# Expert tiles of 128 slots, a search on the raw logits, and a last stage without loops

**Profile.** How to read it: one execution, slowest core, us unless ns; L and a number is a source line. 1 busy time by engine, 2 the same in 40 slices (tenths; PEclk the granted TensorE clock), 3 DMA queues, 4 the chain that set the end, 5 groups by cost and what they waited for, 6 DMA issues and landing times. The chain is left out here.

```text
span 1570.0 us, 23042 instructions
## 1 busy us (share of the span) xinstructions
PE 1095.8 (70%) x6992; PEld 807.8 (51%) x6992; DVE 1177.0 (75%) x2160; ACT 492.6 (31%) x991; POOL 611.9 (39%) x512
## 2 busy tenths in 40 slices
PE   4516554455307978987578988898978898556665
PEld 3415554344203867876146656665656565344444
DVE  6588997944683788887788786777776877477777
ACT  2426665110045432322013232333232333122221
POOL 0010000009700247775661706070706070877775
PEclk9857888567658998999799999999999999888887
DMA  9015555998233004444235554555554555266664
GB/s 345 21 57 216 213 193 173 289 330 306 83 107 121 1 15 151 170 167 149 90 104 165 163 165 141 164 175 167 151 164 141 164 172 173 91 191 196 200 194 143
DMA packets 254749, 251.98 MB, mean 160 GB/s; under 512 B 19520, under 2 KB 239040, under 8 KB 252608
## 3 DMA queue, kind: packets, MB, share of 16 engines
q1 hardware_dynamic: 207008, 182.87, 37.1%
q10 hardware_dynamic: 35360, 34.35, 7.2%
q0 software_dynamic: 12288, 33.57, 6.8%
HBM read 145.60 MB, written 105.12 MB: 160 GB/s over the span
## 5 line engine op out<-in xcount | busy, mean ns | idle before, releaser
L1716 POOL TENSOR_TENSOR j_acc<-j_acc,j_pr 128x1024 f32<-128x1024 f32 x80 | 189.3, 2366 | 20.8 <-DVEq L1788 9.9
L1582 PE MATMUL j_hp<-j_xT,j_wa 128*128 128x256 f32 x768 | 183.8, 383 | 0.0
L1582 PEld LDWEIGHTS j_hp<-j_xT,j_wa 128*128 128x128 f32 x768 | 147.7, 193 | 27.8 <-issue 8.1
L1889 POOL DMA_INDIRECT m_gt<-slots_out,m_ix x128 | 127.5, 996 | 56.3 <-issue 31.0
L1716 POOL TENSOR_TENSOR j_acc<-j_pr 128x1024 f32<-128x1024 f32 x8 | 18.8, 2352 | 329.1 <-DVEq L1788 329.1
L1104 POOL DMA_INDIRECT slots_in<-g_xr,SIDX x108 | 120.8, 1119 | 38.3 <-issue 32.0
L1607 PE MATMUL j_slot<-K,j_sh 128*128 128x512 f32 x224 | 117.0, 641 | 21.4 <-DVE j_prod L1749 12.0
L1757 DVE TENSOR_REDUCE j_sc<-j_prod 128x32 f32<-128x1024 f32 x104 | 127.7, 1228 | 3.6
L1607 PE MATMUL j_slot<-V,j_sh 128*128 128x512 f32 x224 | 114.1, 624 | 21.2 <-DVE j_pr L1780 16.0
L1656 ACT COPY j_ob<-j_op 128x512 f32<-128x512 f32 x96 | 56.3, 586 | 216.5 <-PE j_op L1594 216.4
L590 PE MATMUL c_vtp<-ident,c_v 128*128 128x128 f32 x256 | 44.6, 347 | 105.1 <-DVE c_v L517 105.1
(11 more groups left out here) (305 smaller groups left out, 2469.5 us busy)
## 6 DMA issues: line engine op xcount, KB each, us to landing
slots_in<-zero SPq DMA_DIRECT2D x24, 1024.0 KB, 5.3
j_xs<-slots_in SPq DMA_DIRECT2D x96, 256.0 KB, 3.2
j_wa<-in_L_ffn_W_dram SPq DMA_DIRECT2D x192, 128.0 KB, 2.7
slots_out<-j_ob ACTq DMA_DIRECT2D x96, 256.0 KB, 2.6
v_powers<-c_v SPq DMA_DIRECT2D x16, 1024.0 KB, 4.0
e_table<-padded_taps SPq DMA_DIRECT2D x32, 512.0 KB, 7.3
e_table<-v_powers SPq DMA_DIRECT2D x32, 512.0 KB, 6.1
j_wb<-in_L_ffn_W_dram SPq DMA_DIRECT2D x96, 128.0 KB, 3.0
```

The lines of the kernel that those rows point to most:

```text
L1582: last = pe.matmul(hp[b][:, i, :], WA[b][:, i, d, :], xT[b][:, d, :], start=(d == 0), stop=(d == KD - 1))
L1716: pool.tensor_tensor(dst, first[:], PR[n % NPR][:], ALU.add).then_inc(folded, 1)
L1889: pool.indirect_dma_start(gt[b][:, n, :], None, o_dram, bass.IndirectOffsetOnAxis(ix[b][:, n:n + 1], 0)).then_inc(got[b], 16)
```

**Starting point.**

| what the profile shows | before |
| --- | --- |
| median time | 1579.62 us |
| profiled execution, its span | 1571.74 us, 1570.0 us |
| busy over the span: PE, DVE, ACT, POOL | 1095.8, 1177.0, 492.6, 611.9 us |
| 620 to 740 us (120 us): PE, DVE, POOL busy; DMA share | 104.76, 97.19, 89.25 us; 0.46 |
| 760 to 800 us (40 us): PE, DVE busy | 22.74, 37.76 us |
| 870 to 1370 us (500 us): PE, DVE, POOL busy; clock; DMA share | 429.85, 373.11, 197.79 us; 0.97; 0.53 |
| 1400 to 1570 us (170 us): PE, DVE, POOL busy; DMA share | 109.41, 129.35, 113.35 us; 0.63 |
| transposes of expert rows (L1570), 384 records | 58.7 us busy |
| moved rows of V (L1607), 224 records | 114.1 us busy |
| weights W1 and W3 by DMA (j_wa), 192 issues of 128 KB | 2.7 us to landing |

**Task.**

```python
xn = layernorm(x)
s = xn + ripple(xn)      # 8 heads: 13 offsets back (0, 1, 2, 4, ..., 2048), a convolution of 7 taps, linear attention; then @ Wo
scores = softmax(xn @ Wg)                       # 32 experts
weights, indices = top_k(scores, 4)
C = 4 * T * 4 // 32                             # at most 2048 pairs for each expert
for e in range(32):                             # tokens whose choice is e, at most C
    out = (silu(xg @ W1[e]) * (xg @ W3[e])) @ W2[e] * w
    y = y.at[tok].add(out)
g = silu(y + shared_swiglu(xn))
x = x + s * g
```

**Modification.**

- The slots are now padded to tiles of 128, not 256, for each expert: 160 tiles, worked on as 80 groups of two tiles, each tile with weights of its own expert. The products with W1 and W3 become 8 of 128 columns for a group instead of 4 of 256; a group loads six weight blocks of 128 KB instead of three. The table of steps begins at 17 and not at 52. The slot buffer has 20 MB, and 20 blocks of 1 MB are cleared instead of 24.
- Routing: the four largest are searched in the logits as they stand in PSUM, by halves, with the exponentials moved behind the slot numbers. The one-hot rows of all four choices are built once and kept; the running sums over tiles and over experts are scans instead of five doubling steps each. The counts are multiplied after the 6th projection instead of the 21st.
- ScalarE, not GpSimd, makes the second copy of V. All 32 tiles are scattered in the first stage, none in the next.
- The last stage is written out, without loops. Indices go straight to the gather instead of by a copy; the minimum moves from DVE to ACT (as a Relu), and the addition of the normed rows moves from DVE to PE (a product with the identity).

The diff, cut to its core:

```diff
-NGR = T * TOPK // GT + NE
-SLOTS = NGR * GT
+NTL = T * TOPK // P + NE
+NGR = NTL // 2
+SLOTS = NTL * P
...
-SENT_EARLY = 27
+CLEARS = SLOTS // 1024
...
+                pool.wait_ge(routed, 1)
                 for j in range(NJ):
-                    pool.wait_ge(v_taken, j + 1)
-                    pool.tensor_copy(V[:, :, j, :], by_head(vs[j % 2][:])).then_inc(v_copied, 1)
-
-                pool.wait_ge(routed, 1)
-                for j in range(SENT_EARLY):
                     pool.wait_ge(row_in[j % RING], 16 * (j // RING) + 16)
...
-                last.then_inc(lg_ready, 1)
+                    if i in (TURNS // 2, TURNS):
+                        last.then_inc(lg_ready, 1)
...
                         act.wait_ge(vt_ready, j - 1)
-                    act.copy(vs[b][:], qvp[b][:, D:2 * D]).then_inc(v_taken, 1)
+                    act.copy(vs[b][:], qvp[b][:, D:2 * D]).then_inc(vs_ready, 1)
+                    act.copy(V[:, :, j, :], by_head(qvp[b][:, D:2 * D])).then_inc(v_taken, 1)
...
-                    if j == 4:
+                    if j == EXP_AFTER:
                         act.wait_ge(shifted, 1)
-                        act.activation(E[:], E[:], ACT.Exp).then_inc(exped, 1)
+                        act.activation(E, E, ACT.Exp).then_inc(exped, 1)
+                        act.activation(W4, W4, ACT.Exp).then_inc(exped, 1)
                 keep_turned(NJ - 1)
...
+                    own = range(n * NJ // 2, (n + 1) * NJ // 2)
+                    ve.wait_ge(lg_ready, n + 1)
+                    for j in own:
+                        ve.max(M8[:, j, :], lg[n][:, j % (NJ // 2), :])
+                    ve.drain()
+                    for j in own:
+                        ve.max_index(I8[:, j, :], M8[:, j, :], lg[n][:, j % (NJ // 2), :])
...
+                tt(OH, over_choices(ie[:].unsqueeze(1).to_broadcast([P, NJ, NE])),
+                   IF[:, :, 0:TOPK].rearrange("p j n -> p n j").unsqueeze(3).to_broadcast([P, TOPK, NJ, NE]), ALU.is_equal)
+                a3 = by_expert(A).rearrange("p e j -> p j e")
+                tt(a3, OH[:, 0, :, :], OH[:, 1, :, :], ALU.add)
+                for n in range(2, TOPK):
+                    tt(a3, a3, OH[:, n, :, :], ALU.add)
...
+                link(ve.tensor_tensor_scan(B, FRESH, A, 0.0, ALU.mult, ALU.add))
+                link(ve.tensor_copy(sa[:], by_expert(B)[:, :, NJ - 1]))
                 ve.sem_inc(tot_ready, 1)
+                tt(B, B, A, ALU.subtract)
...
+                tt(by_expert(B), by_expert(B), over_tokens(ng[:]), ALU.add)
+                tt(by_expert(A), by_expert(B), over_tokens(sa[:]), ALU.is_ge)
+
+                link(ve.scalar_tensor_tensor(SL.rearrange("p j e -> p e j"), by_expert(A), 4.0 * SLOTS, by_expert(B),
+                                             ALU.mult, ALU.add))
+                tt(OH, OH, over_choices(SL), ALU.mult)
+                link(ve.tensor_reduce(POS[:].rearrange("p j n -> p n j"), OH, AX_X, ALU.add))
...
-    START, END = 52.0, elapsed(STEPS * NH - 1)
+    START, END = 17.0, elapsed(STEPS * NH - 1)
...
-        WA = [k.sb(f"j_wa{b}", [P, 2, KD, HM]) for b in range(2)]
-        WB = [k.sb(f"j_wb{r}", [P, D]) for r in range(RING)]
+        WA = [k.sb(f"j_wa{b}", [P, 2, 2, KD, HM]) for b in range(2)]
+        WB = [k.sb(f"j_wb{r}", [P, 2, D]) for r in range(RING)]
...
-                    for i, w in enumerate((w1, w3)):
-                        sp.dma_start(WA[b][:, i, :, :], w[bass.ds(e, 1)].rearrange("e (k p) n -> p (e k) n", p=P)
-                                     ).then_inc(wa_in[b], 16)
+                    for t in range(2):
+                        for i, w in enumerate((w1, w3)):
+                            sp.dma_start(WA[b][:, t, i, :, :], w[bass.ds(e[t], 1)].rearrange("e (k p) n -> p (e k) n", p=P)
+                                         ).then_inc(wa_in[b], 16)
                     if first < 1:
 
                         sp.wait_ge(o_ready, g - RING + 1)
-                    sp.dma_start(WB[r][:], w2[bass.ds(e, 1)].rearrange("e p n -> p (e n)")).then_inc(wb_in[r], 16)
-
-                for n, j in enumerate(range(SENT_EARLY, NJ)):
-                    if n >= RING:
-
-                        sp.wait_ge(sent[n % RING], 16 * TOPK * (n // RING))
-                    sp.dma_start(xr[n % RING], token_rows(xn1_dram, j)).then_inc(row_in[n % RING], 16)
...
                     for i in range(2):
-                        for d in range(KD):
-                            last = pe.matmul(hp[b][:, i, :], WA[b][:, i, d, :], xT[b][:, d, :],
-                                             start=(d == 0), stop=(d == KD - 1))
+                        for t in range(2):
+                            own = slice(t * P, (t + 1) * P)
+                            for d in range(KD):
+                                last = pe.matmul(hp[b][:, i, own], WA[b][:, t, i, d, :], xT[b][:, d, own],
+                                                 start=(d == 0), stop=(d == KD - 1))
...
-                def step(j, b, first):
-                    if not first:
-                        pool.wait_ge(got[b], 4 * TOPK * (j - b))
-                        pool.sem_inc(waited, 1)
-
+                for j in range(NJ):
+                    b = j % RING
+                    if j >= RING:
+
+                        pool.wait_ge(got[b], 16 * TOPK * (j // RING))
                         pool.wait_ge(f_ready, j - RING + 1)
-                        pool.sem_inc(waited, 1)
-                    pool.tensor_copy(ix[b][:], GIDX[:, bass.ds(j, 1), :].rearrange("p a n -> p (a n)")
-                                     ).then_inc(ix_ready, 1)
-                    pool.wait_ge(ix_ready, j + 1)
-                    pool.sem_inc(waited, 1)
                     for n in range(TOPK):
                         pool.indirect_dma_start(gt[b][:, n, :], None, o_dram,
-                                                bass.IndirectOffsetOnAxis(ix[b][:, n:n + 1], 0)).then_inc(got[b], 16)
-                by_rings(pool, NJ, step)
...
+                    rows_of(pe, j)
+                    pe.matmul(ap[b][:], ident[:], xr[r][:], start=False, stop=False)
...
+                    act.activation(by_head(ex[b]), heads(Q, j), ACT.Relu, scale=-1.0).then_inc(min_ready, 1)
                     act.wait_ge(min_ready, j + 1)
-                    act.activation(ex[b][:], ex[b][:], ACT.Exp).then_inc(ex_ready, 1)
-
...
+                    part = link(ve.scalar_tensor_tensor(th[b][:], th[b][:], 0.5, ap[b][:], ALU.mult, ALU.mult))
```

More of the change, by code:

```diff
@@ L1000, in stage_projections_and_routing @@
     TURNS = NJ // JB
-    COUNT_AFTER = 21
+    COUNT_AFTER = 6
+    EXP_AFTER = 20
     w1s, w3s, w2s = WS
@@ L1275, in ts, with over_choices, over_tokens, by_expert @@
                     link(ve.tensor_scalar(o, a, s1, s2, op0, op1))
[L1277 to L1284, removed]
-                for n in range(2):
[L1286 to L1300, removed]
+                def over_choices(a):
+                    return a.unsqueeze(1).to_broadcast([P, TOPK, NJ, NE])
+                def over_tokens(a):
+                    return a.unsqueeze(2).to_broadcast([P, NE, NJ])
+                def by_expert(a):
+                    return a.rearrange("p (e j) -> p e j", j=NJ)
+                for n in range(2):
+                    own = range(n * NJ // 2, (n + 1) * NJ // 2)
[5 more added lines that the diff above has]
+                        ve.max_index(I8[:, j, :], M8[:, j, :], lg[n][:, j % (NJ // 2), :])
                 ve.drain()
@@ L1328, in _ @@
[L1328 to L1345, removed]
+                ts(ng[:], ng[:], 1.0 / P, (P - 1.0) / P - 0.5 + 0.5 / P, ALU.mult, ALU.add)
+                ts(ng[:], ng[:], MAGIC, MAGIC, ALU.add, ALU.subtract)
@@ new lines, in _ @@
+                link(ve.tensor_tensor_scan(ends[:], ones[:, 0:NE], ng[:], 0.0, ALU.mult, ALU.add))
+                tt(sa[:], ends[:], ng[:], ALU.subtract)
+                ts(sa[:], sa[:], float(P), None, ALU.mult)
+                tt(ng[:], sa[:], cnt[:, 0, :], ALU.add)
+                ve.sem_inc(cnt_taken, 1)
+                ts(sa[:], sa[:], float(CAP), None, ALU.add)
+                tt(by_expert(B), by_expert(B), over_tokens(ng[:]), ALU.add)
+                tt(by_expert(A), by_expert(B), over_tokens(sa[:]), ALU.is_ge)
@@ L1593, in outputs @@
                     for t in range(2):
-                        last = pe.matmul(op[:, t, :], gate[b][:, t * P:(t + 1) * P], WB[r][:], start=True, stop=True)
+                        last = pe.matmul(op[:, t, :], gate[b][:, t * P:(t + 1) * P], WB[r][:, t, :], start=True, stop=True)
                     last.then_inc(o_ready, 1)
@@ L1805, in stage_mix1 @@
         cT = [k.sb(f"m_cT{b}", [P, KD, P]) for b in ring]
-        ix = [k.sb(f"m_ix{b}", [P, TOPK], U32) for b in ring]
         gt = [k.sb(f"m_gt{b}", [P, TOPK, D]) for b in ring]
@@ L1813, in stage_mix1 @@
         hT = [k.sb(f"m_hT{b}", [P, KD, P]) for b in two]
-        s1 = [k.sb(f"m_s1{b}", [P, D]) for b in two]
```

(134 more changed lines are left out.)

193 lines of the change are left out of this document (56 added, 137 removed).

**Effect.** Run time went down by 4.4%.

The kernel after takes 1508.12 us (median of 4 runs, 1505.6 to 1513.61), the kernel before 1578.32 us (median of 4). The ratio is 0.9564, with a 95% interval of 0.9526 to 0.9602: about 70 us less.

The account below looks back on a forecast made before the run. TensorE was taken to bound the expert stage and GpSimd's gathers the last stage. Savings of 35 us (expert), 25 us (last) and 6 us (first stage) sum to 66 us less: 1513 us, between 1487 and 1546.

Parts of the forecast that it names:

- the expert stage: Expert stage of some 620 us: set by TensorE, counted to lose 35 us.
- the last stage: Last stage: runs at the pace of GpSimd's gathers, 5.95 us a tile falling to 5.1; counted to lose 25 us.
- the first stage: First stage: earlier routing lets the scatter of all 128 end at about 734 instead of 739 us; 6 us less.
- the term for the groups: Expert stage: 80 groups at 3.8 us, 304 us, instead of 96 at 3.6 us, 346 us; 42 us less.
- weight traffic: Expert stage: doubled weight loads eat some of the 42 us gained, leaving 35 us.
- The earlier start of the table: Expert stage: expert work now also fills the first head, which ran almost without experts; no size given.
- 128-column products: Expert stage: 16 records a group at 0.131 us, 2.1 us against 1.9 for eight of 256 columns.
- The feared case: Expert stage: products don't overlap weight loads, 0.286 us a record, 200 us more PE, kernel near 1710 us; no separate chance.
- The index copy and the waits around it: Last stage: without them four gathers remain, 5.1 us a tile instead of 5.95; 32 tiles save 27 us.
- the length of a gather: Last stage: each gather taken at 0.96 us plus 0.30, four to a tile.
- the scatter: First stage: all 128 take 188 us; starting some 35 us earlier, they end at about 734 instead of 739 us.
- the second pass: First stage: starts about 10 us earlier, since it waited for routing, and ends at about the scatter's time.

**Why the prediction was right, and where its steps were not.**

The forecast was 1513 us, and 1508 were measured. By the profiled spans the change took away 62 us, where 66 were forecast. That the sum came so near is in part luck, because its steps missed on both sides: the expert stage gave 25 us more than forecast, the last stage 9 less and the first stage 15 less, and 5 were lost ahead of them.

**The main cause: 16 groups fewer for TensorE.** The expert stage was forecast to be TensorE's and to lose 35 us; it lost 59.6, from 619.8 to 560.2. The mechanism is shown: with room for 96 groups put back into the new kernel, 16 of them empty, the stage took 627.5 us and the kernel 1572 us, as before the change. What was mis-sized is the term for the groups. It counted TensorE's busy time alone, 42 us for 96 groups at 3.6 us against 80 at 3.8, and took off 7 for weight traffic. The 42 us came out: TensorE's busy time in the stage fell by 42.8 us, from 520.2 to 477.4. (The forecast took the stage for fuller than it was: it added up 577 us from groups of records that overlap, where TensorE was busy for 520.2.) But its idle time fell too, by 16.8 us, where the forecast let it stay; with the 16 empty groups put back, 55.9 us of busy time and 11.4 of idle time returned, 4.2 us a group in all. Why the idle time goes with the groups stays open, since it is made of other waits in each kernel. And the traffic costs next to nothing at 80 groups: with one set of weights for both tiles, half the weight loads, the stage was 2.1 us shorter, no more than it varies by. The earlier start of the table, which the forecast named but did not count, is worth about 5 to 9 us: begun at 52 again, the stage took 568.9 us.

**128-column products.** They were forecast at 0.131 us a record, as in the first stage; in the seven heads they took 145.6 us for 1170 records, 0.124 each. The feared case, weight loads that show and 0.286 us a record, did not come: in the 476 us of the seven heads, TensorE's products were busy for 424.3 us and its weight loads for 295.4, so at least 243 us of them lie beside each other. The Trainium skill, "TensorE: Matmul & The Clock Gate", section "Step-by-step: what each phase is for", says that the weights of the next tile load while this tile's matmul runs; the trace agrees, by these 243 us.

**The last stage.** It was forecast to be GpSimd's and to lose 25 us, a tile in four gathers of 0.96 + 0.30 us. It lost 16.3, and 18.5 (202.9 to 184.4) when it was the only thing changed. The index copy and the waits around it gave what was counted for them, 27 us: without the gathers' own busy time the stage fell by 26.5 us, from 75.4 to 48.9. The step that failed is the length of a gather. Their busy time rose from 127.5 to 137.7 us, 0.996 to 1.076 us in the mean. All gathers over 1.2 us began while VectorE ran an operation that reads two inputs from SBUF: 70 of the 128 gathers began so, with 1.183 us in the mean, and 47 in the kernel before, with 1.070; the others took 0.95. With two of VectorE's operations on each tile reading PSUM instead, the mean was 0.979 us and the stage 173.9 us, 12.7 less. That more than covers the 9 us by which the term was too large.

**The first stage.** Here the step failed outright: 6 us less were forecast, 8.7 more came. Routing did come 34 us earlier in the stage, as forecast. But the forecast took the scatter for what ends the stage, at 739 us in the kernel before. It ended there at 733.6, as the 159 us of busy and idle time that were added to its start hold the 5.7 us ahead of it; the stage ended at 747.3, when the second pass over the tiles was done. In the new kernel the scatter, forecast to end at 734 us, did end the stage, but at 757, since it stood still for 24.1 us after five tiles: SyncE's load of the sixth tile of rows stands behind its store of the shared expert's first tile, which the second pass makes. With four more loads issued ahead of that store the stage took 248.4 us instead of 264.8, and the kernel 1493.0 us (8 us of its shorter span come from the last stage, whose code was untouched). The head start is only worth what the queues of the other engines let through. Another step there missed as well: the second pass was to start 10 us earlier and started about 4 earlier in the stage (the first operation of VectorE on keys came 97.1 us in before, 93.3 after). TensorE waited 4.7 us for the totals at its sixth projection, where it had not before at the 21st, and the first copy of K now waits for the first pass and not for routing.

**What was not forecast.** All ahead of the first stage took 5.1 us more, with code that is the same but for the number of blocks cleared. Six profiles with the new kernel's front part reach the scan's first addition on GpSimd at 283.9 to 287.6 us, two with the old one at 281.4 and 281.7, and clearing 24 blocks again left it at 284.6. What it comes from is open.

**What to carry to other kernels.**

Padding is work: where an engine is busy for nearly all of a long stage, count the padded units first. A removed unit can be worth more than its busy time: here 16 groups took 42.8 us of TensorE's busy time and 16.8 of its idle time with them, and brought back 55.9 and 11.4. That the two go together was measured in this stage alone. When a result comes earlier, follow the queue of every engine that has to feed its user, SyncE's too: a load written behind a store waits for what the store waits for. Before a result is hurried, see which engine ends the stage. And when GpSimd sets the pace with indirect DMAs, look at where VectorE's operands lie.

**What the runs showed of the hardware.**

An indirect DMA on GpSimd is held up by a VectorE operation with both inputs in SBUF that runs as it begins, even by a comparison that reads two small broadcast tables. In the kernel after, VectorE ran

```profile
553.64 5.49 DVE L1275 TENSOR_TENSOR K<-h_ends,h_ig 128x5120 f32<-128x5120 f32 x1
559.16 5.49 DVE L1349 TENSOR_REDUCE g_low<-K 128x160 f32<-128x5120 f32 x1
```

and the scatter issued at 554.51 took 5.46 us, to 559.97, where the comparison ended at 559.13; those from 560.28 on, beside the reduction with its one input, took 0.97 to 0.98 us. The Trainium skill, "SBUF — State Buffer", section "Who interferes with whom", says that a VectorE instruction with two SBUF inputs contends with a GpSimd instruction that reads SBUF. The trace agrees: in the last stage of the kernel after, the 58 gathers that did not begin beside such an operation took 0.949 us in the mean and none over 1.0, and the other 70 took 1.183. Two of VectorE's operations on each tile made to read PSUM took 12.7 us off that stage of 187.

Doubling the weight loads made 2.1 us at 80 groups of expert work and a DMA share of 0.68, within the 4 us by which that stage varies, while with 16 empty groups added, at 0.71, TensorE waited 35.8 us for its token tiles. A DMA share alone does not tell when a transfer comes late.
